# Mamba2 layer with a ternary MLP on 8 cores: x weighed straight out of PSUM, x loaded as four tiles, the first residual panel issued earlier, and the first-half state sums of two heads by one matmul per chunk

### What is the reference?

```python
# x: (4, 2048, 2048); one state-space layer, then a ternary MLP, each with a residual and a layernorm
proj = x @ in_proj_w.T                               # gate 4096, hbc 4096 + 128 + 128, dt 64
gate, hbc, dt = split(proj)
hs, B, C = split(silu(causal_conv4(hbc) + conv_b))   # hs: 64 heads of 64; B, C: 128, shared by all heads
dt = softplus(dt + dt_bias); A = -exp(A_log)
state = state * exp(dt * A) + (dt * x_t) outer B_t   # for each head, over 2048 steps, state 64 x 128
y = state @ C_t + D * hs
y = rmsnorm(y * silu(gate)) * norm_weight
x = layernorm(x + y @ out_proj_w.T)
xq = quantize_int8(rms_norm(x))                      # both by token
h = silu(xq @ sign(W_g).T) * (xq @ sign(W_u).T)
out = layernorm(x + h @ sign(W_d).T)
```

### What does the change do?

- The first-half state sums of both heads are one accumulation of 8 matmuls with 128 columns into `pb[3]`, the bank of the first-half transposes; VectorE copies the 128 columns to every eighth column of `pw` before the scan (signal `first_v`). The next block's first-half transposes wait for that copy.
- The own half of x is weighed out of PSUM, as the first half was; ScalarE's plain copy of it now waits for the weighing and stands one eviction later in ScalarE's order.
- x lies in SBUF as four tiles of 512 columns, each filled by a DMA with 16 KB rows, in place of one tile with 1 KB pieces.
- In the opening, both halves of block 0 have accumulators of their own, and some steps on VectorE and ScalarE change places.
- The first residual panel is issued when weight unit 1 has landed, and the other three when unit 4 has; before, all four waited for unit 3.

```diff
@@ -102,7 +102,7 @@
 
 
     y_b = [at(b * 2048, T, BF16) for b in range(32)]
-    x_f = at(65536, NKC * 2 * T, BF16).rearrange("p (k t) -> p k t", k=NKC)
+    x_f = [at(65536 + q * 16384, NKC * 512, BF16).rearrange("p (k t) -> p k t", k=NKC) for q in range(4)]
     p_row = at(131072, 2051, BF16)
     acc_c = [at(135176, T, F32), at(139272, T, F32)]
     y1_t = acc_c[1]
@@ -135,7 +135,7 @@
     c_row = at(22528, T + 4, BF16)
     mask_t = at(24608, 128, BF16)
     dt_t, t1_t, a_t, e_t = at(24864, T, F32), at(28960, T, F32), at(33056, T, F32), at(37152, T, F32)
-    acc_0 = at(41248, T, F32)
+    acc_0 = [at(45344, T, F32), at(41248, T, F32)]
     reset_t = at(0, T, F32)
     decx_t = at(8192, 512, BF16)[64:128, :]
     last_t = at(58144, 8, F32)
@@ -170,7 +170,7 @@
     a_out, dec_out, dec_in = dsig("a_out"), dsig("dec_out"), dsig("dec_in")
     decr_v = sig("decr_v")
     abc_in = [dsig("abc_in0"), dsig("abc_in1")]
-    st_mm, scan_v = sig("st_mm"), sig("scan_v")
+    st_mm, first_v, scan_v = sig("st_mm"), sig("first_v"), sig("scan_v")
     exp_s, clamp_v, mixw_v = sig("exp_s"), sig("clamp_v"), sig("mixw_v")
     y_mm, y_v, sq_s, sq_mm = sig("y_mm"), sig("y_v"), sig("sq_s"), sig("sq_mm")
     g_mm, g_v = sig("g_mm"), sig("g_v")
@@ -294,7 +294,7 @@
             if g[0] == "dt":
                 t.wait_ge(wdt_in, 0)
                 for k in range(NKC):
-                    mm = te.matmul(out[64 * (g[1] // 2):64 * (g[1] // 2) + 64, :], w_dt[:, k, :], x_f[:, k, g[1] * 512:(g[1] + 1) * 512],
+                    mm = te.matmul(out[64 * (g[1] // 2):64 * (g[1] // 2) + 64, :], w_dt[:, k, :], x_f[g[1]][:, k, :],
                                    start=(k == 0), stop=(k == NKC - 1))
             else:
                 unit = g[1] + 1 if g[0] in ("H", "G") else 0
@@ -310,7 +310,7 @@
                 else:
                     t0, n = g[-1] * 512, 512
                 for k in range(NKC):
-                    mm = te.matmul(out[:, 0:n], wv[:, k, lo:lo + 128], x_f[:, k, t0:t0 + n],
+                    mm = te.matmul(out[:, 0:n], wv[:, k, lo:lo + 128], x_f[t0 // 512][:, k, t0 % 512:t0 % 512 + n],
                                    start=(k == 0), stop=(k == NKC - 1))
             mm.then_inc(proj_mm.mark(g), 1)
 
@@ -325,6 +325,8 @@
                     t.wait_ge(tr_s, b - 1)
                 before = b - 1 if b else "B"
                 t.wait_ge(tr_v, before, part)
+                if b and part == 0:
+                    t.wait_ge(first_v, b - 1)
             dst = pb[3 + part][:, :].bitcast(BF16)
             for c in range(8):
                 mm = te.transpose(dst[:, c * 128:(c + 1) * 128], src[:, c * 128:(c + 1) * 128], identb)
@@ -338,10 +340,10 @@
             else:
                 t.wait_ge(g_v, 1)
                 t.wait_ge(dt_v, "wcol")
+            for c in range(8):
+                te.matmul(pb[3][:, 0:128], bt_t[0][:, c * 128:(c + 1) * 128], xw_p[:, c * 128:(c + 1) * 128],
+                          start=(c == 0), stop=(c == 7))
             for j in range(2):
-                for c in range(8):
-                    te.matmul(pb[5 + j][:, 0:512:8], bt_t[0][:, c * 128:(c + 1) * 128],
-                              xw_p[:, c * 128 + j * 64:c * 128 + (j + 1) * 64], start=(c == 0), stop=(c == 7))
                 for c in range(7):
                     mm = te.matmul(pb[5 + j][:, c + 1:512:8], bt_t[1][:, c * 128:(c + 1) * 128],
                                    xw_m[:, c * 128 + j * 64:c * 128 + (j + 1) * 64], start=True, stop=True)
@@ -447,7 +449,7 @@
             elif u == 0 and tt < 3:
                 t.wait_ge(proj_ev, groups[-3 + (tt - len(groups)) % 3])
             elif u == 0 and tt < 5:
-                t.wait_ge(*((tr_v, 31, 0) if tt == 3 else (tr_s, 31)))
+                t.wait_ge(*((first_v, 31) if tt == 3 else (tr_s, 31)))
             elif u == 0:
                 t.wait_ge(*((y_v, 31, "y1", 1) if tt < 7 else (rs_v, 0)))
             for k in range(8):
@@ -678,18 +680,15 @@
             if b:
                 conv(b, half, p_row, b, acc_c[half], lambda: None, whole=False)
             else:
-                conv(0, half, p_row, 0, acc_c[half], lambda: v.wait_ge(silu_s, "B", half))
+                conv(0, half, p_row, 0, acc_0[half], lambda: None)
 
         def weigh(b, part):
-            if part:
-                v.wait_ge(tr_s, b)
-            else:
-                v.wait_ge(tr_mm, b, 0)
+            v.wait_ge(tr_mm, b, part)
             if b == 0:
                 v.wait_ge(dt_v, "wcol")
             else:
                 v.wait_ge(st_mm, b - 1)
-            src = (xT_t if part else pb[3][:, :].bitcast(BF16)).rearrange("p (c h d) -> p c h d", c=8, h=2)
+            src = pb[3 + part][:, :].bitcast(BF16).rearrange("p (c h d) -> p c h d", c=8, h=2)
             dst = (xw_m if part else xw_p).rearrange("p (c h d) -> p c h d", c=8, h=2)
             wv = w_colr[:, :, part, 2 * b:2 * b + 2].unsqueeze(3).to_broadcast([128, 8, 2, 64])
             ve.tensor_mul(dst, src, wv).then_inc(tr_v.mark(b, part), 1)
@@ -717,6 +716,8 @@
             v.wait_ge(dec_in, b)
             if b:
                 v.wait_ge(y_mm, b - 1, 1)
+            ve.tensor_copy(pw[:, 0:1024:8], pb[3][:, 0:128]).then_inc(first_v.mark(b), 1)
+            v.wait_ge(first_v, b)
             ve.tensor_tensor_scan(s_all, dec_x, pw[:, :], 0.0, ALU.mult, ALU.add).then_inc(scan_v.mark(b), 1)
 
         def gated(b):
@@ -786,19 +787,19 @@
         conv_block(0, 0)
         v.wait_ge(proj_ev, ("B", 2))
         conv_quarter("B", ("B", 1, "first"), 2, b_row[:, T:T + 1027], 32, acc_c[1])
+        v.wait_ge(proj_ev, ("H", 0, 2))
+        conv_quarter("H", (0, 1, "first"), 2, p_row[:, T:T + 1027], 0, acc_0[1])
         v.wait_ge(proj_ev, ("halo",))
         v.wait_ge(proj_ev, ("C", 0))
-        v.wait_ge(silu_s, 0, 0)
+        v.wait_ge(silu_s, "B", 0)
         conv_quarter("C", ("C", 0, "first"), 0, c_row[:, 1:T + 4], 33, acc_c[0])
-        v.wait_ge(proj_ev, ("H", 0, 2))
-        conv_quarter("H", (0, 1, "first"), 2, p_row[:, T:T + 1027], 0, acc_0)
         steps()
         v.wait_ge(proj_ev, ("B", 3))
         conv_quarter("B", ("B", 1), 3, b_row[:, T:T + 1027], 32, acc_c[1])
         v.wait_ge(proj_ev, ("C", 1))
         conv_quarter("C", ("C", 0), 1, c_row[:, 1:T + 4], 33, acc_c[0])
         v.wait_ge(proj_ev, ("H", 0, 3))
-        conv_quarter("H", (0, 1), 3, p_row[:, T:T + 1027], 0, acc_0)
+        conv_quarter("H", (0, 1), 3, p_row[:, T:T + 1027], 0, acc_0[1])
         v.wait_ge(dt_mm, "w")
         ve.tensor_copy(w_col, pw[:, :]).then_inc(dt_v.mark("wcol"), 1)
         v.wait_ge(dt_mm, "bias")
@@ -1118,10 +1119,10 @@
                     s.wait_ge(y_v, b - 2, "y1", 1)
                     s.wait_ge(tr_mm, b - 2, 1)
                 dst = hs_m[b % 2]
-            se.activation(dst, acc_0 if (b, half) == (0, 1) else acc_c[half], AF.Silu).then_inc(silu_s.mark(b, half), 1)
+            se.activation(dst, acc_c[half] if b else acc_0[half], AF.Silu).then_inc(silu_s.mark(b, half), 1)
 
         def plain_x(b):
-            s.wait_ge(tr_mm, b, 1)
+            s.wait_ge(tr_v, b, 1)
             if b:
                 s.wait_ge(y_mm, b - 1, 1)
             se.copy(xT_t, pb[4][:, :].bitcast(BF16)).then_inc(tr_s.mark(b), 1)
@@ -1153,12 +1154,12 @@
         evict("B", 1)
         evict("halo")
         evict("H", 0, 1)
-        s.wait_ge(conv_v, ("B", 0), 0)
-        se.activation(b_fm[:, 0:T], acc_c[0], AF.Silu).then_inc(silu_s.mark("B", 0), 1)
         evict("dt", 2)
         evict("B", 2)
         evict("C", 0)
         evict("H", 0, 2)
+        s.wait_ge(conv_v, ("B", 0), 0)
+        se.activation(b_fm[:, 0:T], acc_c[0], AF.Silu).then_inc(silu_s.mark("B", 0), 1)
         silu(0, 0)
         evict("dt", 3)
         s.wait_ge(proj_ev, ("dt", 3))
@@ -1191,11 +1192,10 @@
                 evict("H", b, 0)
             if b >= 2:
                 squares(b - 2)
-            if b < 33:
-                plain_x(b - 1)
             if b < 32:
                 evict("H", b, 1)
             if b < 33:
+                plain_x(b - 1)
                 exp_l(b - 1, 0)
             if b < 32:
                 evict("H", b, 2)
@@ -1336,8 +1336,7 @@
                          in_=wip_d[m]).then_inc(mix_in[(m + 1) % 2].mark(m), 16)
 
         def load_x(q):
-            ge.dma_start(out=x_f[:, :, q * 512:(q + 1) * 512],
-                         in_=x_q_d[q].rearrange("p (k t) -> p k t", k=NKC)).then_inc(x_in[q].mark(0), 16)
+            ge.dma_start(out=x_f[q].rearrange("p k t -> p (k t)"), in_=x_q_d[q]).then_inc(x_in[q].mark(0), 16)
 
         ge.dma_start(out=w_dt.rearrange("p k j -> p (k j)"), in_=wdt_d).then_inc(wdt_in.mark(0), 16)
         load_x(0)
@@ -1422,8 +1421,10 @@
 
     def ffn_sync(ye, y):
         y.wait_ge(proj_mm, ("G", 31, 1))
-        y.wait_ge(unit_in[3], 3)
+        y.wait_ge(unit_in[1], 1)
         for pn in range(4):
+            if pn:
+                y.wait_ge(unit_in[4], 4)
             for tt in range(NTT):
```

### What does the profiler show before the change?

How to read it: one execution, slowest core, us unless ns; L and a number is a source line. 1 busy time by engine, 2 the same in 40 slices (tenths; PEclk the granted TensorE clock), 3 DMA queues, 4 the chain that set the end, 5 groups by cost and what they waited for, 6 DMA issues and landing times.

```text
span 2421.4 us, 36961 instructions; the slowest of 8 cores (2391.4 to 2421.4 us)
## 1 busy us (share of the span) xinstructions
PE 2316.9 (96%) x12723; PEld 1134.1 (47%) x12844; DVE 1425.0 (59%) x2259; ACT 1034.6 (43%) x996; POOL 86.5 (4%) x165
## 2 busy tenths in 40 slices
PE   3889999999999999699999999999999999999998
PEld 1445455555555555244444444444444444444443
DVE  0667787878878875334566666622136666662223
ACT  0455566666666662001644444442214343434220
POOL 1000000000000000000000000000000000000000
PEclk9999999999999999899999999999999999999999
DMA  9533343343343345844554444457765555558433
GB/s 147 97 79 79 79 108 89 79 116 81 85 113 79 97 100 100 210 79 105 157 91 87 88 88 88 88 117 160 160 150 87 87 88 87 87 88 217 79 70 139
DMA packets 65876, 256.04 MB, mean 106 GB/s; under 512 B 7584, under 2 KB 16224, under 8 KB 45088
## 3 DMA queue, kind: packets, MB, share of 16 engines
q0 software_dynamic: 29712, 160.80, 39.0%
q1 hardware_dynamic: 35984, 92.87, 12.1%
HBM read 388.95 MB, written 25.49 MB: 171 GB/s over the span
## 4 chain that ended last, share of the span: by engine, by line
PE 87%; DMA 7%; DVE 2%; issue 2%; ACT 2%; SPq 0%; DVEq 0%; POOL 0%; ACTq 0%; another core or an unknown queue 0%; POOLq 0%
PE pb L505 26%; PE pb L313 24%; PE pb L567 13%; PE pw L567 4%; PE pw L505 4%; PE pb L454 4%; PE pw L359 2%; DMA space<-x_q 2%; DMA space<-a_dram 2%; DMA space<-x_tok 2%; PE pb L580 1%; PE pw L343 1%; PE pb L499 1%; PE pw L454 1%; PE pw L346 1%
## 5 line engine op out<-in xcount | busy, mean ns | idle before, releaser
L313 PE MATMUL pb<-space 128*128 128x512 bf16 (+1 forms) x3087 | 699.6, 380 | 13.1 <-DMA space<-wip 4.4
L505 PE MATMUL pb<-space 128*128 128x512 f16 x2976 | 652.9, 379 | 2.1 <-DVE space L937 1.2
L1235 ACT ACTIVATE space<-space 128x4096 f16<-128x4096 bf16 x96 | 345.8, 3606 | 437.8 <-DMA space<-wd 232.3
L313 PEld LDWEIGHTS pb<-space 128*128 128x128 bf16 x3184 | 304.7, 99 | 356.3 <-issue 12.8
L505 PEld LDWEIGHTS pb<-space 128*128 128x128 f16 x2976 | 291.1, 98 | 353.7 <-issue 3.5
L567 PE MATMUL pb<-space 128*128 128x512 f16 x1536 | 336.6, 379 | 0.0
L1245 ACT ACTIVATE space<-space 128x512 f16<-128x512 f32 x128 | 80.5, 630 | 433.7 <-DVE space L899 422.7
L661 DVE SCALAR_TENSOR_TENSOR space<-space 128x1024 f32<-128x1024 bf16 x192 | 246.4, 1283 | 14.3 <-DVE space L661 0.9
L567 PEld LDWEIGHTS pb<-space 128*128 128x128 f16 x1536 | 150.2, 98 | 181.3
L1054 DVE SCALAR_TENSOR_TENSOR space<-pw,space 128x512 f32<-128x512 f32 x16 | 12.0, 751 | 253.6 <-PE pw L567 252.9
L454 PE MATMUL pb<-space 128*128 128x512 bf16 x610 | 138.8, 384 | 19.4 <-DVE space L846 18.3
(11 more groups left out here) (171 smaller groups left out, 2256.8 us busy)
## 6 DMA issues: line engine op xcount, KB each, us to landing
space<-wgu POOLq DMA_DIRECT2D x64, 1024.0 KB, 9.2
space<-wip POOLq DMA_DIRECT2D x33, 1024.0 KB, 8.6
space<-a_dram SPq DMA_DIRECT2D x64, 512.0 KB, 5.6
space<-wd POOLq DMA_DIRECT2D x32, 1024.0 KB, 9.2
space<-wop POOLq DMA_DIRECT2D x16, 1024.0 KB, 8.6
space<-x_q POOLq DMA_DIRECT2D x4, 2048.0 KB, 51.4
space<-dec_dram SPq DMA_DIRECT2D x32, 256.0 KB, 3.9
space<-x_tok SPq DMA_DIRECT2D x32, 256.0 KB, 10.1
```

What stands on the lines that cost most here:

```text
L313: mm = te.matmul(out[:, 0:n], wv[:, k, lo:lo + 128], x_f[:, k, t0:t0 + n], start=(k == 0), stop=(k == NKC - 1))
L505: mm = te.matmul(bank[:, :], lhs[:, k, off:off + 128], rhs[:, k, :], start=(start and k == 0), stop=(stop and k == 7), skip_group_check=no ...
L1235: se.sign(slot_f16[slot_of(n)], slot_bf[slot_of(n)]).then_inc(wsign.mark(n), 1)
```

### What were the times without the change?

| | before |
|---|---|
| timed runs, slowest core | 2412.4, 2783.1, 2788.9 us |
| profiled execution, its own time | 2423.0 us |
| its span | 2421.4 us (cores: 2391.4 to 2421.4 us) |
| TensorE busy | 2316.9 us, 96% |
| VectorE busy | 1425.0 us, 59% |
| ScalarE busy | 1034.6 us, 43% |
| TensorE waiting for x at the start (L297) | 33.2 us |
| TensorE's granted clock, mean of the span, slowest core | 0.989 |

### Faster or slower?

Faster: a run takes 1.5% less time than it did.

The changed kernel takes 2377.05 us (median of four runs, 2376.57 to 2377.82); the kernel before took 2412.4 and 2416.2 us in the same comparison. The ratio is 0.9846, with a 95% interval of 0.9822 to 0.987: 1.5% faster, which is within 2%. (Two further runs of the kernel before, in which cores ran at a lower granted clock, are left out.) The time lies in the range of the prediction, 11 us above its point.

A forecast was written before the change was run, and what follows sets the result against it. TensorE was taken as the bound, busy for 96% of the span. Terms 14 + 22 + 10 + 3 = 49 us off 2412.4 make 2363; with some given back to contention, 2366 us, range 2342 to 2392.

The forecast's parts named there:

- the give-back: Over the whole kernel: some of the 49 us given back to contention, so 2366 us in place of 2363.
- the base: The time that the gains were taken off: 2412.4 us, the undisturbed timed run of the kernel before.
- the residual's: Before the quantized tiles: the first panel about 28 us earlier ends a 16.8 us wait and slow matmuls behind it: 22 us.
- the state sums': In each of 32 blocks: eight first-half matmuls of 128 columns replace sixteen of 64, saving some 0.43 us: 14 us.
- the opening's: At the kernel's start: x in whole pieces and a new order win 3 of the 33 us waited for x.
- the third, for the waits for weighed x: In the head-pair loop: weighing no longer waits for ScalarE's copy; 10 of 16.4 us of waits gained, clock included.
- VectorE's 4.5 idle microseconds: In the head-pair loop: VectorE idles some 4.5 us in each 25.6 us, so the added copy should hide.

### Why was the prediction 11 us too low, and which of its steps failed?

**The main cause.** The change makes the kernel 1.5% faster, 2377.1 us against some 2414. The largest part is the early residual panel: with the panels late again, and all else changed, the kernel took 2398.0 us, and with the early panel alone the kernel before took 2398.5 us. So 17 to 21 of the 37 us are its own. The rest is the shorter block of two heads, 25.20 us in place of 25.63, and the end of TensorE's waits for weighed x, some 10 us when done alone; these two depend on each other. In the opposite direction the MLP, in whose code nothing was changed, grew by 8.2 us on the slowest core (1266.0 to 1274.2 us).

**The steps that failed.** The prediction summed four gains to 49 us, gave 3 us back to contention and took 46 us off a timed run of 2412.4 us: 2366. In the profiles, 53.2 us were gained up to the MLP and 8.2 lost in it. So the term that was mis-sized is the give-back, 3 us where 8.2 were lost; and the base was wrong, as the gains were read from an execution of 2423.0 us and taken off one of 2412.4. These two make 5 and 10 us too little, and the gains being 4 us larger than forecast takes some of it back; that is the 11 us. Of the four gains, the residual's was right in size and cause; the state sums' was right in size by luck, for a wrong reason; the opening's failed; and the third, for the waits for weighed x, counted as an addition what in fact holds the shorter block up.

**The residual panel: right.** The prediction read that TensorE stood for 16.8 us for residual copies that were issued only after the fourth weight unit, and gave 22 us for issuing the first panel earlier. The stretch from the last mixes to the first transpose of the quantized tiles fell by 23.3 us: the stop of 16.78, four small ones of 0.75, and 2.5 us of matmuls behind the stop at the lower clock (31 took 9.79 us, where the pace ahead of the stop makes 7.3); about 1 us is left over.

**The state sums: the right size for a wrong reason.** The prediction held that a microsecond is won in the blocks only where TensorE passes fewer columns or stands still less, and then that 8 matmuls of 128 columns, which pass the same 1024 columns, take half as long as 16 of 64, as each takes some 53 ns. With the sums done by head again, 16 matmuls of 64 columns into neighbouring columns, the block stayed at 25.20 us and the 16 took 0.47 us, just as long as the 8 of 128. What halves the pace is the store to every eighth column: with the own-half sums moved from such columns to neighbouring ones their 448 matmuls fell from 30.2 to 18.2 us and the block from 25.20 to 24.82 us. The new accumulation gains because it stores side by side, and because VectorE spreads the 128 columns with a single copy of 0.29 us. The forecast of 14 us was met (31 x 0.43 = 13.3), since the 53 ns were read from the right line; that they belonged to the stores was not seen, and so neither was that half of the cost (the own-half sums) is still there. The Trainium skill states in "PSUM — Partial Sum Buffer", in its specifications for TRN2: cachelines of 8 bytes, "any non-contiguous AP slows matmuls significantly". The traces agree, and give the size for 4-byte sums at every eighth column: 54 ns against 29 for 64 columns.

**The waits for weighed x: no term of their own.** The prediction took 10 of the 16.4 us, as if this part added to the others. Done alone in the kernel before it gave some 10 us; on the profiled core, which had waited longer than the others, it gave 15.9 with the clock. More to the point, it holds the others up: with only the weighing put back the kernel took 2452.1 us, 36 us more than the kernel before any change in the same comparison. The loop from scan to scan, through the broadcast, the exponentials, ScalarE's copy and the convolution, then takes 26.38 us in the round read and 26.73 at the median, while TensorE needs 25.20 us a block. The prediction's sentence that VectorE's 4.5 idle microseconds would hide the added copy counted idle time and not this loop; the copy hides in the changed kernel, where the weighing no longer waits for ScalarE's copy of x.

**The opening: 3 us forecast, 0.7 measured.** The first quarter of x landed 1.9 us sooner (TensorE began at 21.64 and not 23.49 us), but ScalarE could not start. Its constants, which come in small pieces by SyncE's queue, were complete at 15.25 us before and at 48.37 us after, so TensorE waited 11.2 us at the eviction of the first group. The second quarter was then begun at 50.69 us, where it was 50.25 before. The constants were issued within a microsecond of the same times (the last at 6.09 and 6.92 us), and both queues issue the same transfers in the same order. On the profiled cores of all three kernels with x in 1 KB pieces the constants were complete at 15.1 to 15.6 us, on those of all five with 16 KB rows at 48.0 to 49.6 us, whatever else was put back. That leaves the layout of x as the cause, though it was not run by itself. The Trainium skill says in "DMA: Bandwidth & Descriptors", under queues, rings and completion order, that each DMA engine goes round the queues by whole packets; that fits what the profile counts in the first 60 us, 6798 packets for 8.61 MB on the queue of x before and 1172 for 9.08 MB after, beside 1120 small ones on SyncE's queue in both, but no run here shows the order in which they went.

**The MLP: 3 us forecast, 8.2 lost.** The prediction said only that some would be given back to contention, and had no place for it. These are the times from the first transpose of the quantized tiles to the end, for the later core of each pair (0 and 1, 2 and 3, 4 and 5, 6 and 7), beside the distance of the two cores of the pair at that transpose:

| kernel | distance of the pair, us | later core's time to the end, us |
|---|---|---|
| before | 20 to 23 | 1264.1 to 1267.8 |
| changed, weighing put back | 13 to 16 | 1268.4 to 1270.1 |
| changed, residual late | 10 to 13 | 1268.1 to 1273.3 |
| before, residual early | 9.5 to 10.2 | 1265.7 to 1271.8 |
| before, weighed out of PSUM: three pairs | 9 to 13 | 1264.6 to 1270.2 |
| the same, fourth pair | 1.9 | 1274.5 |
| changed | 1 to 4 | 1269.9 to 1275.0 |
| changed, first-half sums by head | 2 to 4 | 1271.5 to 1278.0 |
| changed, own-half sums side by side | 1 to 4 | 1271.9 to 1273.4 |

The closer together the two cores of a pair arrive, the longer the later one tends to take: 1265.5 us at the median at 20 us and more, 1270.1 at 9 to 16, 1273.3 at 4 and less, with ranges that overlap. On the slowest core it is lost at the turn of the MLP, where the stores of the accumulator land later (a median of 9.6 us, against 7.5 before, in the 100 us around it). The kernel before kept its pairs apart by an accident: one core of each pair had the stop of 16 to 17 us for the residual and 11 to 16 us of waits for weighed x, the other only 4 to 5 and 5 to 7. That the distance is the cause is argued and not shown: no run moved the cores apart and changed nothing else, and at 10 to 13 us one pair of the same kernel gave 1268.1 and another 1273.3. So is memory shared by the pair as the reason. The Trainium skill has the two cores of a pair share one HBM stack and its bandwidth ("HBM Reference", specifications and the text below them), which fits.

**The base.** The terms were read from a profiled execution of 2423.0 us and taken off a timed run of 2412.4. The profiled core had 16.4 us of waits for weighed x; the later cores of the other three pairs in the same execution had 10.8 to 11.9 us and were done at 2412.3 to 2417.2 us, so a part of the waits that the sum counted on was that core's alone. The profiled times of the two kernels are 45 us apart, the timed ones 35 to 39.

### What carries over to other kernels?

Read the pace of a matmul group beside one of the same shape that stores side by side: if 64 columns take as long as 128, look at where the output goes before merging matmuls. Before adding work to an engine with idle time, follow the chain that leads from one block's work to the same work in the next block, through all engines and transfers, and compare its length with the block; the edit that shortened that loop here was worth 10 us alone and 75 us together with the rest. Issue a transfer when its buffer is free and its first user is near, a panel at a time, and take terms read from a profile off that profile's own time. After a change, look at the stretches that it does not touch as well: here one of them gave 8 us back.

### What did the runs show of the hardware?

- 64-column matmuls with fp32 sums at every eighth PSUM column: 54 ns each; at neighbouring columns: 29 ns, each with a weight load of 128 columns of its own.
- After a stop of 5.36 us TensorE was granted 0.50 of its clock for the next microseconds; with the weighing put back 79.6 us of longer span stood against 54.0 us of waits for it.
- Small transfers on SyncE's queue, issued by 7 us, were complete at 48.0 to 49.6 us in the five kernels that load x in rows of 16 KB by the other queue, and at 15.1 to 15.6 us in the three that load it in pieces of 1 KB.
- One of the first residual panel's copies of 256 KB, issued with three further panels behind it, landed after 36 us; with the others held back no wait for the residual was left.
